# Another order of the levels on all engines of an audio tower, and no fill products on TensorE

## The chip, the cores and the metric

The kernel runs on one core of a Trainium2 chip. The metric is the device time of one execution in microseconds (us); the times of the kernel before are those of three runs and of one profiled execution.

## The reference

An audio tower in float32. The input is (16, 750, 64): 16 sequences of 750 samples in 64 channels. It is smoothed, strided by 4 to 180 tokens and projected to 256 features; then come a recurrent attention (a state of 16x16 for each of 16 heads, one step for each token), a mixture of 6 experts of which 2 count, an attention over heads and batch, and a product with a frequency matrix, each on a layer norm and added to the stream:

```python
h = _L0_tok_ref(x, ...)                      # smoothing, taps, projection, layer norm
h = h + _L0_attn_ref(_layernorm(h), ...)     # per token: s = s*w + (s.a) b + v k ; y = s.q
h = h + _L0_ffn_ref(_layernorm(h), ...)      # base + shared + 2 of 6 routed experts
h = h + _L1_attn_ref(_layernorm(h), ...)     # softmax attention, gated by head
h = h + _L1_ffn_ref(_layernorm(h), ...)      # ifft(fft(h) @ w) + bias, folded into one matrix
```

## The kernel before

The 180 tokens are worked in 6 chunks of 30 tokens (480 columns: 30 tokens by 16 sequences). For each chunk there are stages: `conv` (smoothing and taps), `light` (projection, two layer norms), `heavy` (all projections of the recurrent attention), `rest` and `early` (the Gram products of the chunk), `late` (the scan over the 30 tokens on the DVE, steps s1 to s29, with two halves joined by mid0 and mid1; then UQ0, UQ1, yq, st and the new state), `light_back` (group norm, Wo, router, experts) and `att` (the attention over heads and the result). A stage is a list of levels, one name each (lines 68 to 88).

The order of the levels is written out by hand in `ORDER` (line 92): one list of words, where `@3` says that the following levels are of chunk 3. `plan` (line 215) turns it into a list, and each engine runs through the whole list with `play` (line 231) and takes from it what it has in a level. So `ORDER` fixes the instruction order of TensorE, DVE, ScalarE (ACT), GpSimd (POOL) each; between engines only semaphores order the work. In the middle of the kernel three chunks are in work at once: att of chunk c-1, late and light_back of c, heavy and early of c+1, conv and light of c+2. For the attention's levels sc, p, e, z, t, av and o, the number is that of a tile of 128 columns.

`warm` (line 473) issues fills: products of the identity with 240 columns of the parameters, into a bank that is written anew behind it. Nobody reads them. `FILL` (line 195) says before which level and in which chunk, and how many; each is two passes on TensorE. In the code they stand before or behind one of the waits of their level. The largest are those before rk (1, 9, 4, 13, 16 and 8 in chunks 0 to 5), before Wo and base1 of chunk 5 (11 and 7), and before gn_mean and gn_var of chunk 0 (5 and 4). `centre` has 4 in the table, but its level doesn't call `warm`.

Lines that the prediction steps on: ss is line 662 on TensorE, g1 491, UQ 775 and 779, vp 486, am 495, result 982, G 792, gn_mean 799, gn_var 806, rk 688, GB and GK 695. On ACT: am_sb 1175, result_sb 1296 and 1297 and the four output DMAs 1301, G_sb 1225, gn_sq 1007, gn_std 1012 and 1014, aqe 1195. On the DVE: wm 1440, cum 1444, rn 1447, utok 1568, yq 1578, st 1581, sn 1587, gn_xc 1372, k2 1455, sa 1480 and 1482, rkp 1462, gated 1608. On POOL: mix0 1817, kmix 1820 and 1823, snew 1855, bw 1834, sq 1837, sk 1843. G waits for out_sb of the chunk before, gn_mean for G_sb and yq1, sa for bw and kkn, rkp for sk, GB0 for aqe, UQ0 for utok, UQ1 for yq0 and st0, g1 for rn, am1 for am_sb0, mix0 for am_sb1.

Of the kernel before, what the change touches and what calls it, by code (L numbers as in the profile page):

```python
# [58 lines left out]
def offsets(pack):  # L59
# [48 lines left out]
    norm @0 UQ0 yq0 @1 Pd g1_sb vp @0 st0 @1 v_sb kkn am0 am_sb0 @0 G_sb @1 am1 @0 UQ1 @1 am_sb1 mix0 kmix @0
    gn_mean yq1 st1 sn snew gn_xc gn_sq @1 bw k2 @0 gn_var @1 sq sa rk @0 gn_std @1 sk aqe rkp @0 gn_out bonus
    @1 GB0 pl gbm0 @0 gated @1 vt @0 Wo @1 rkv @0 h1 @1 gbe0 rkb GB1 gbm1 kt bt @0 ln2_mean @2 proj @0 ln2_xc @2  # L110
    proj_sb @1 gbe1 GK0 @2 ln0_sq @0 ln2_sq @2 ln0_var @1 gke0 AC0 @2 ln0_std @1 mt0 @2 ln0_affine @1 mt1 @2
    ln0_out @1 ace0 aco0 @2 ln1_mean @0 ln2_var @2 ln1_xc @1 GK1 @0 ln2_std ln2_out @2 ln1_sq @1 gke1 @0 router
# [10 lines left out]
    @1 s27 @3 taps6 @2 kkr1 @3 taps7 @0 ln4_xc @2 kk_sq1 r @3 conv_sb @0 ln4_sq @1 s28 @0 h_bias @2 wm r_sb @0
    ln4_var @2 cum ss @0 ln4_std @1 s29 @0 res_h0 @2 rn @0 res_h1 @2 ek @1 utok @2 g1 norm @1 UQ0 @0 ln4_out @2
    Pd @1 yq0 @2 g1_sb vp @1 st0 @2 v_sb kkn am0 @0 result @2 am_sb0 am1 @1 UQ1 @2 am_sb1 mix0 @0 result_sb @2
    kmix @1 G yq1 st1 G_sb sn snew gn_mean gn_xc gn_sq @2 bw k2 @1 gn_var @2 rk @1 gn_std @2 sq sa sk rkp aqe @1
    gn_out bonus @2 pl GB0 gbm0 @1 gated @2 vt @1 Wo @2 rkv @1 h1 @2 rkb gbe0 GB1 gbm1 kt bt @1 ln2_mean @3 proj
# [1854 lines left out]
```

## Time and profile before

| | us |
|---|---|
| median of 3 runs | 1234.36 |
| lowest, highest | 1229.84, 1248.07 |
| the profiled execution | 1235.11 |
| its span, first to last instruction | 1233.4 |
| mean granted TensorE clock | 0.902 |

The page of the profile gives the busy time of each engine over the span, and the same in 40 slices of 30.8 us (a digit is tenths). PE is TensorE's products, PEld its weight loads, which overlap them; PEclk is the granted TensorE clock, where 0.5 is 1.2 GHz and 1.0 is 2.4 GHz.

```profile
PE 1023.2 (83%) x19666; PEld 657.9 (53%) x19666; DVE 739.6 (60%) x1197; ACT 467.4 (38%) x663; POOL 180.1 (15%) x105
...
PE   6893768889989979989899989899888787677876
...
DVE  2323476475677485688475877556884846654242
ACT  2263523634315544326453446343265412012212
...
PEclk9986887989978989979999979999899999688877
```

### The profile page before, as it was taken

To read this page: it belongs to the slowest core of one execution; us is meant where nothing else is said; L and a number is where in the kernel's file an instruction comes from. 1 tells how busy PE (TensorE), PEld (TensorE's weight loads), DVE (VectorE), ACT (ScalarE), POOL (GpSimd) and SP (SyncE) were. 2 spreads that over 40 slices of the span, in tenths; PEclk is the share of its full clock that TensorE was granted. 3 is DMA by queue.
4 is the path that set the end of the run, shared out by engine and by line. 5 is a ranking of instruction groups with operands and counts; after the bars stand their busy time and mean duration, and the time that the engine had idled before them with its cause. 6 is when DMAs were issued, how large, how long until landed. Compare 5 with 4: busy or idle time off the path is not lost.

```text
span 1233.4 us, 41921 instructions
## 1 busy us (share of the span) xinstructions
PE 1023.2 (83%) x19666; PEld 657.9 (53%) x19666; DVE 739.6 (60%) x1197; ACT 467.4 (38%) x663; POOL 180.1 (15%) x105
## 2 busy tenths in 40 slices
PE   6893768889989979989899989899888787677876
PEld 5541534457565547465567465566545473553453
DVE  2323476475677485688475877556884846654242
ACT  2263523634315544326453446343265412012212
...
PEclk9986887989978989979999979999899999688877
...
## 3 DMA queue, kind: packets, MB, share of 16 engines
...
## 4 chain that ended last, share of the span: by engine, by line
PE 70%; DVE 10%; issue 8%; ACT 6%; POOL 6%; DMA 0%; SPq 0%; POOLq 0%; DVEq 0%; ACTq 0%
PE pp L486 9%; PE fz L695 7%; PE ff L495 5%; PE pp L481 5%; PE ff L486 5%; PE fz L710 3%; PE fz L576 3%; PE fz L706 3%; PE ff L491 3%; PE pp L894 2%; PE pp L942 2%; PE pp L924 2%; PE fz L754 2%; PE ff L481 2%; PE pp L982 2%
## 5 line engine op out<-in xcount | busy, mean ns | idle before, releaser
L1808 POOL TENSOR_TENSOR arena<-arena,XN 128x960 f32<-128x960 f32 x24 | 52.0, 2188 | 360.0 <-DVE arena L1418 360.0
...
L486 PE MATMUL pp<-xn,prm 128*128 128x480 f32 x192 | 86.4, 597 | 7.4 <-DVE xn L1377 7.4
L1560 DVE TENSOR_TENSOR PdE<-U,wkv 128x64 f32<-128x64 f32 (+13 forms) x168 | 84.3, 502 | 2.6
L1564 DVE TENSOR_REDUCE U<-PdE 128x32 f32<-128x64 f32 (+13 forms) x168 | 73.6, 438 | 5.8
L1578 DVE SCALAR_TENSOR_TENSOR Y_sb<-fz,meo,Y_sb 128x480 f32<-128x480 f32 x24 | 17.2, 718 | 94.6 <-PE fz L779 94.2
L710 PE MATMUL fz<-arena,wkv 30*32 30x120 f32 x1536 | 68.6, 260 | 0.9 <-DVE arena L1500 0.9
L486 PE MATMUL ff<-arena,prm 128*128 128x480 f32 x144 | 64.8, 588 | 4.1 <-ACT l_g L1160 2.9
L706 PE MATMUL fz<-arena,S 32*32 32x120 f32 x1280 | 61.8, 260 | 4.2 <-DVE arena L1500 4.2
L486 PEld LDWEIGHTS pp<-xn,prm 128*128 128x128 f32 x192 | 36.1, 197 | 52.8 <-issue 37.2
L695 PE MATMUL fz<-arena,U 32*32 32x120 f32 x1536 | 45.1, 273 | 22.9 <-ACT arena L1195 22.9
L1817 POOL TENSOR_TENSOR arena<-arena 128x960 f32<-128x960 f32 x6 | 13.3, 2210 | 340.7 <-ACT arena L1175 340.7
L1007 ACT ACTIVATE xcsq<-xcsq 128x480 f32<-128x480 f32 x48 | 27.7, 600 | 92.7 <-DVE xcsq L1372 92.6
L695 PEld LDWEIGHTS fz<-arena,U 32*32 32x32 f32 x1536 | 41.8, 110 | 34.6 <-issue 33.8
L775 PE MATMUL fz<-wkv,U_tok 30*32 30x92 f32 x1536 | 49.2, 247 | 7.0 <-issue 7.0
L491 PE MATMUL ff<-arena,prm 128*128 128x480 f32 (+2 forms) x96 | 49.3, 642 | 5.1 <-DVE arena L1410 2.6
L779 PE MATMUL fz<-wkv 30*32 30x32 f32 x1536 | 46.4, 193 | 7.6 <-issue 7.6
L576 PE MATMUL fz<-Xs,diag 128*64 128x240 f32 x384 | 48.6, 373 | 0.9 <-ACT Xs L1054 0.8
L495 PE MATMUL ff<-lwk,prm 16*128 16x480 f32 (+1 forms) x120 | 41.4, 669 | 7.7 <-ACT arena L1165 4.0
L779 PEld LDWEIGHTS fz<-wkv 30*32 30x32 f32 x1536 | 43.6, 109 | 6.7 <-issue 6.7
L495 PE MATMUL ff<-low,prm 32*128 32x480 f32 x96 | 31.4, 735 | 18.0 <-DVE arena L1418 15.2
L775 PEld LDWEIGHTS fz<-wkv,U_tok 30*32 30x32 f32 x1536 | 35.3, 110 | 18.3 <-issue 18.3
...
## 6 DMA issues: line engine op xcount, KB each, us to landing
...
```

Source lines behind the costliest of these rows:

```text
L481: last = mm(dst, w("ones256"), src[:, k, :], start=(i == 0), stop=(i == 1))
L486: last = mm(dst[:, h, :], w2(wt, k)[:, h * P:(h + 1) * P], src[:, k, :], start=(k == 0), stop=(k == 1))
L491: last = mm(dst, w2(wt, k), src[:, k, :], start=(k == 0), stop=(k == 1))
L495: return mm(dst, w(wt, rows, r0)[:, h * P:(h + 1) * P], src[r0:r0 + rows, :], start=True, stop=True)
L576: last = mm(acc[64 * g:64 * g + 64, :, :], diag[:, part, f, :], Xs[:, f, 8 * g:8 * g + 8, part:part + TC], start=(part == 0 and f == 0), s ...
L695: last = mm(fu[r, b, 0:120], keys[r, a * B + b, :], AQE[r, a * B + b, :, :], start=True, stop=True)
L706: mm(fu[r, b, 0:120], S0[r, a * B + b, :], AQE[r, a * B + b, :, :], start=True, stop=False, skip_group_check=True)
L710: last = mm(fu[r, b, 0:120], V_tok[k, a * B + b, :], GKs[k, b, :, :], start=(c == 0), stop=True, skip_group_check=True)
L775: mm(fu[r, b, 0:92], U_tok[k, a * B + b, :], GBt[k, a * B + b, :], start=True, stop=False, skip_group_check=True)
L779: last = mm(fu[r, b, 60:92], V_tok[k, a * B + b, :], K_tok[k, a * B + b, :], start=False, stop=True, skip_group_check=True)
L1560: tt_(prod.rearrange("p (e i) n -> p e i n", e=2), Ue[:, :, :, first:t + 1], M1p[:, :, t, first:t + 1].unsqueeze(2).broadcast_to([P, 2, HS ...
L1564: v.tensor_reduce(U[:, :, t], prod, AX, ALU.add).then_inc(s("u"), 1)
```

## The change

`FILL` becomes empty, so no fills are issued, and the wait that Wo of chunk 5 had with them (for b_rstd) goes. `ORDER` holds the same levels in another order; the lists of all four engines change. For the constants, the product of `centre` counts on `fold_ps` in place of a semaphore of its own, and the sum behind it on `centre` in place of `bp`; the counts that are waited for follow.

The main part of the order, for the stretch in which chunk 3 is in heavy (TensorE's own levels, before and after):

```text
before: 3:lo 1:W1 3:lo2_0 1:k 1:W2 3:lo2_1 1:q 3:lo2_2 1:hl 1:V1 3:lo2_3 1:V0 2:mid0 1:sc0 2:mid1 1:sc1
 4:smooth1 3:wa 1:sc2 3:k1 4:taps0 4:taps1 1:av0 3:z 1:sc3 1:av1 3:kp 4:taps2 1:av2 4:taps3 3:km0 4:taps4
 1:av3 1:Wo1 4:taps5 3:km1 1:ln4_mean 4:taps6 4:taps7 3:r 1:ln4_var 3:ss 1:res_h0 1:res_h1 3:g1 2:UQ0 3:vp
 3:am0 1:result 3:am1 2:UQ1 2:G 2:gn_mean 2:gn_var 3:rk 3:GB0 2:Wo 3:GB1 2:ln2_mean 4:proj 3:GK0
after:  3:lo 1:W1 1:k 1:W2 3:lo2_0 1:q 3:lo2_1 1:hl 1:V1 3:lo2_2 2:mid0 1:V0 3:lo2_3 1:sc0 2:mid1 4:smooth1
 1:sc1 3:wa 1:sc2 3:k1 1:av0 1:sc3 4:taps0 3:z 1:av1 4:taps1 4:taps2 3:kp 1:av2 4:taps3 3:km0 1:av3 4:taps4
 1:Wo1 4:taps5 4:taps6 4:taps7 3:km1 1:ln4_mean 3:r 1:ln4_var 3:ss 2:UQ0 3:g1 2:UQ1 3:vp 1:res_h0 3:am0
 1:res_h1 3:am1 1:result 2:G 2:gn_mean 2:gn_var 3:rk 3:GB0 2:Wo 3:GB1 2:ln2_mean 4:proj 3:GK0
```

On the DVE, s4 to s14 run without a tmp between them, the steps from s17 on come in fewer and longer groups, and the end of the scan is `s26 ln4_xc s27 s28 s29 utok wm cum rn yq0 st0 kkn ln4_out yq1 st1 sn k2 gn_xc sa rkp` where it was `s26 h3 s27 kkr1 ln4_xc s28 wm cum s29 rn utok ln4_out yq0 st0 kkn yq1 st1 sn gn_xc k2 sa rkp`. On POOL snew goes from behind kmix to ahead of mix0. On ACT, ln4_sq goes ahead of kk_sq1 and r_sb ahead of conv_sb; the rest of that stretch keeps its order. In chunk 0, z and km0 go ahead of two and of five groups of taps of chunk 1, and rk ahead of GB0. In the last chunk result of chunk 4 goes ahead of UQ0, and G ahead of UQ1.

The diff, its core (of the two orders, the lines of the start and those around UQ0 of chunk 3):

```diff
-    @0 smooth0 diag centre shift smooth_sb0 smooth1 smooth_sb1 taps0 taps1 taps2 taps3 taps4 taps5 taps6 taps7
-    conv_sb proj ln0_var fold_base proj_sb ln0_sq fold ln0_std ln0_out ln0_affine folds ln1_mean ln1_var ln1_xc
...
-    norm @3 UQ0 @2 ln4_out @4 Pd @3 yq0 @4 g1_sb vp @3 st0 @4 v_sb kkn am0 @2 result @4 am_sb0 am1 @3 UQ1 @4
-    am_sb1 mix0 @2 result_sb @4 kmix @3 G yq1 st1 G_sb sn snew gn_mean gn_xc gn_sq @4 bw k2 @3 gn_var @4 rk @3
-    gn_std @4 sq sa sk rkp aqe @3 gn_out bonus @4 GB0 pl gbm0 @3 gated @4 vt @3 Wo @4 rkv @3 h1 @4 rkb gbe0 GB1
...
+    @0 smooth0 diag centre shift smooth_sb0 smooth1 smooth_sb1 taps0 taps1 fold_base taps2 taps3 taps4 taps5
+    taps6 taps7 conv_sb proj proj_sb ln0_sq ln0_var fold ln0_std ln0_out ln0_affine folds ln1_mean ln1_xc ln1_sq
...
+    utok @2 ln4_std @4 wm @3 UQ0 @4 cum ek rn @3 yq0 @4 g1 norm @3 st0 @4 Pd kkn @3 UQ1 @2 ln4_out @4 g1_sb vp
+    @3 yq1 st1 @4 v_sb @3 sn @2 res_h0 @4 k2 am0 @2 res_h1 @4 am_sb0 am1 @2 result @4 am_sb1 mix0 @2 result_sb
+    @3 G @4 kmix @3 gn_mean G_sb @4 bw @3 gn_xc @4 sq @3 gn_sq gn_var @4 sa sk @3 gn_std @4 rkp aqe @3 gn_out @4
...
 FILL = {
-    "centre": (4, 0, 0, 0, 0, 0),
-    "ln1_mean": (2, 0, 0, 0, 0, 0),
-    "ln1_var": (1, 0, 0, 0, 0, 0),
-    "lo2_0": (3, 0, 0, 0, 0, 0),
-    "rk": (1, 9, 4, 13, 16, 8),
-    "G": (1, 0, 0, 0, 0, 0),
-    "gn_mean": (5, 0, 0, 0, 0, 0),
-    "gn_var": (4, 0, 0, 0, 0, 0),
-    "Wo": (0, 0, 0, 0, 0, 11),
-    "base1": (0, 0, 0, 0, 0, 7),
-    "W1": (2, 0, 0, 2, 0, 0),
-    "sc2": (0, 0, 0, 0, 3, 0),
-    "av0": (0, 0, 0, 0, 3, 0),
-    "sc3": (0, 0, 0, 0, 0, 1),
-    "ln4_var": (0, 0, 0, 0, 0, 1),
+
 }
 FILL = {(c, level): n for level, counts in FILL.items() for c, n in enumerate(counts) if n}
 
@@ -497,7 +484,7 @@
             def setup(c):
                 yield "centre"
                 pe.wait_ge(s("tok_in"), 16)
-                mm(pp[:, 1, 0:2], w("ones256"), w("b_proj"), start=True, stop=True).then_inc(s("centre_ps"), 1)
+                mm(pp[:, 1, 0:2], w("ones256"), w("b_proj"), start=True, stop=True).then_inc(s("fold_ps"), 1)
                 yield "fold"
                 pe.wait_ge(s("rest_in"), 16)
                 pe.wait_ge(s("setup_in"), 96)
@@ -1062,7 +1049,7 @@
                 H = Hf[c % 2]
                 yield "proj_sb"
                 if c == 0:
-                    act.wait_ge(s("centre"), 4)
+                    act.wait_ge(s("centre"), 5)
                 act.wait_ge(s("proj_ps"), 2 * c + 2)
                 upto(act, "xm", c * 4)
                 for h in range(2):
@@ -1340,9 +1327,9 @@
                 ts(cen[:, 0:1], cen[:, 0:1], 1.0 / D, None, ALU.mult).then_inc(s("centre"), 1)
                 dve.wait_ge(s("centre"), 2)
                 ts(wp, wp, cen[:, 0:1], None, ALU.subtract).then_inc(s("centre"), 1)
-                dve.wait_ge(s("centre_ps"), 1)
-                v.tensor_reduce(cen[:, 1:2], pp[:, 1, 0:2], AX, ALU.add).then_inc(s("bp"), 1)
-                dve.wait_ge(s("bp"), 1)
+                dve.wait_ge(s("fold_ps"), 1)
+                v.tensor_reduce(cen[:, 1:2], pp[:, 1, 0:2], AX, ALU.add).then_inc(s("centre"), 1)
+                dve.wait_ge(s("centre"), 4)
                 ts(bpc[:, :], w("b_proj"), cen[:, 1:2], None, ALU.subtract).then_inc(s("centre"), 1)
                 yield "fold_base"
                 dve.wait_ge(s("rest_in"), 16)
@@ -1351,7 +1338,7 @@
                     .then_inc(s("meo"), 1)
                 v.tensor_copy(RA[:, :, 0:96], wb("routed_A").rearrange("p (k n) -> p k n", k=2))
                 v.tensor_copy(RA[:, :, 96:102], wb("router_W").rearrange("p (k n) -> p k n", k=2))
-                dve.wait_ge(s("fold_ps"), 1)
+                dve.wait_ge(s("fold_ps"), 2)
                 v.tensor_copy(rb[:, :], pp[:, 0, 0:EXPERTS]).then_inc(s("prep"), 1)
                 for q in range(QUADS):
                     r, k = slice(32 * q, 32 * q + 32), slice(32 * q, 32 * q + 2)
@@ -1360,7 +1347,7 @@
                     v.tensor_copy(bvq[r, :, :], wb("bv")[r].rearrange("p (h c) -> p h c", h=2)[:, :, 32 * q:32 * q + 32])
                 for k in range(2):
                     v.tensor_copy(sig2[:, :, 8 * k:8 * k + 8], wb("sig", 64).rearrange("p (h n) -> p h n", h=2))
-                dve.wait_ge(s("fold_ps"), 2)
+                dve.wait_ge(s("fold_ps"), 3)
                 tt_(baseW[:, :, :], fold_ps, wb("base_W"), ALU.add).then_inc(s("baseW"), 1)
                 dve.wait_ge(s("meo"), 1)
                 dve.wait_ge(s("prep"), 1)
```

## Rows read from the trace of the kernel before

**Rows 1.** Stretches by GK0: start:end, length, busy PE, PEld, DVE, ACT, POOL, PEclk.

```profile
282.40:464.70 182.30, 161.94 (x3284) 103.75 (x3280) 121.65 (x194) 78.09 (x110) 29.40 (x16) 0.92 0.03 8
464.70:640.30 175.60, 160.37 (x3296) 104.02 (x3294) 121.84 (x194) 77.88 (x110) 29.38 (x16) 0.95 0.03 8
640.30:816.10 175.80, 160.18 (x3302) 104.12 (x3300) 122.02 (x194) 77.77 (x110) 29.41 (x16) 0.96 0.02 7
```

**Rows 2.** Line 476, the fills: count of passes, ns min/median/max, first and last start.

```profile
L476 PE MATMUL ff<-prm x114: 366/366/604, 37.4 to 966.4; 128*128 128x240 f32 x114
...
L476 PE MATMUL pp<-prm x80: 366/366/768, 163.3 to 1217.2; 128*128 128x240 f32 x80
```

**Rows 3.** Stretches around rk of chunk 2 and of chunk 4, columns as in rows 1.

```profile
442.30:452.40 10.10, 4.25 (x21) 1.90 (x24) 9.89 (x8) 6.03 (x7) 3.52 (x2) 0.66 0.01 2
...
785.00:807.00 22.00, 16.74 (x176) 11.74 (x174) 20.43 (x18) 9.78 (x11) 11.33 (x5) 1.00 0.03 8
```

**Rows 4.** Timeline of TensorE, gn_mean to GB0 of chunk 4: start, length, what [idle before].

```profile
787.45 1.88 PE L799 MATMUL pp<-Y_sb,prm 128*128 128x480 f32 x4 [1.06 <-ACT q L1225]
...
793.03 6.64 PE L476 MATMUL ff<-prm 128*128 128x240 f32 x32
...
800.70 1.88 PE L688 MATMUL ff<-arena,prm 128*128 128x480 f32 x4 [1.02 <-DVE arena L1462]
...
803.76 2.46 PE L695 MATMUL fz<-arena,U 32*32 32x120 f32 x88 [1.19 <-ACT arena L1195]
```

**Rows 5.** Timeline of ScalarE, am_sb1 to aqe.

```profile
779.34 1.21 ACT L1175 ACTIVATE arena<-ff,nab 128x480 f32<-128x480 f32 x2 [3.38 <-PE ff L495]
...
780.44 0.81 ACT L1296 ACTIVATE Out<-pp 128x768 f32<-128x768 f32 x1
...
781.54 2.71 ACTq L1301 DMA_DIRECT2D out<-Out  x4
...
786.43 0.97 ACT L1225 ACTIVATE q<-pp 128x960 f32<-128x960 f32 x1 [4.92 <-PE pp L792]
...
795.61 1.00 ACT L1014 ACTIVATE xcsq<-xcsq 128x960 f32<-128x960 f32 x1
...
799.50 4.12 ACT L1195 ACTIVATE arena<-arena,meo 128x960 f32<-128x960 f32 x4 [2.89 <-DVE arena L1482]
```

**Rows 6.** Timelines of POOL (snew, sk) and of the DVE (yq1).

```profile
788.25 1.91 POOL L1855 TENSOR_TENSOR S<-S,PL 128x1024 f32<-128x1024 f32 x1 [2.03 <-DVE S L1587]
...
795.24 3.13 POOL L1843 TENSOR_TENSOR U_tok<-arena 128x960 f32<-128x960 f32 x1
...
784.63 1.47 DVE L1578 SCALAR_TENSOR_TENSOR Y_sb<-fz,meo,Y_sb 128x480 f32<-128x480 f32 x2 [11.99 <-PE fz L779]
```

**Rows 7.** Timeline of TensorE, ss of chunk 4.

```profile
759.32 1.77 PE L662 MATMUL ff<-arena,prm 128*128 128x480 f32 x4
```

**Rows 8.** Timeline of the DVE, cum of chunk 4 and utok of chunk 3.

```profile
756.18 2.15 DVE L1444 TENSOR_TENSOR_SCAN arena<-arena 128x960 f32<-128x960 f32 x1
...
762.24 1.98 DVE L1568 STREAM_TRANSPOSE U_tok<-U 128x1024 f32<-128x1024 f32 x1
```

**Rows 9.** Timelines: am_sb1 and GB0 of chunk 1, GB0 of chunk 3.

```profile
242.79 1.21 ACT L1175 ACTIVATE arena<-ff,nab 128x480 f32<-128x480 f32 x2 [1.30 <-PE ff L495]
...
268.70 4.79 PE L695 MATMUL fz<-arena,U 32*32 32x120 f32 x128
...
627.95 3.48 PE L695 MATMUL fz<-arena,U 32*32 32x120 f32 x128 [1.19 <-ACT arena L1195]
```

**Rows 10.** Timeline of TensorE: fills of ln1_mean, chunk 0.

```profile
37.41 0.97 PE L476 MATMUL ff<-prm 128*128 128x240 f32 x4
```

**Rows 11.** Timelines: fills before sc2 (chunk 4), before Wo, and gated (chunk 5).

```profile
1065.42 2.77 PE L476 MATMUL pp<-prm 128*128 128x240 f32 x6 [1.53 <-DVE turns L1728]
...
1123.54 6.41 PE L476 MATMUL pp<-prm 128*128 128x240 f32 x22 [2.19 <-ACT xcsq L1014]
...
1127.02 1.16 DVE L1608 TENSOR_TENSOR xn<-q,xcsq 128x960 f32<-128x960 f32 x1
```

More of the change, by code:

```diff
@@ L108 @@
[L108 to L112, printed above, removed]
@@ L123 @@
[L123 to L127, printed above, removed]
@@ L173 @@
-    ln4_mean @4 s27 @5 r kkr1 @3 ln4_xc @5 kk_sq1 @3 ln4_sq @4 s28 @3 h_bias @5 wm @3 ln4_var @5 r_sb cum ss @3
-    ln4_std @4 s29 @3 res_h0 res_h1 @5 ek rn @4 utok @5 g1 norm @4 UQ0 @3 ln4_out @5 Pd @4 yq0 @5 g1_sb vp @4
-    st0 @5 v_sb kkn am0 @3 result @5 am_sb0 am1 @4 UQ1 @5 am_sb1 mix0 @3 result_sb @5 kmix @4 G yq1 st1 G_sb sn
-    snew gn_mean gn_xc gn_sq @5 bw k2 @4 gn_var @5 sq sa rk @4 gn_std @5 sk rkp aqe @4 gn_out bonus @5 GB0 pl
-    gbm0 @4 gated @5 vt @4 Wo @5 rkv @4 h1 @5 rkb gbe0 GB1 gbm1 kt bt @4 ln2_mean ln2_xc @5 gbe1 GK0 @4 ln2_sq
@@ new lines @@
+    taps0 @0 s19 @1 k1_sb @0 snew @1 z z_sb @2 taps1 @1 z_abs @0 s20 @2 taps2 @1 z_log kp @0 s21 s22 s23 s24 @2
+    taps3 @1 k_sb @0 s25 @1 km0 kkr0 @2 taps4 @1 mk_sb0 lsig @2 taps5 taps6 @1 kk_sq0 @0 s26 @1 km1 ld @0 s27 @2
+    taps7 @1 r kkr1 mk_sb1 @0 s28 s29 @1 kk_sq1 r_sb @0 utok @1 ss @2 conv_sb @1 wm @0 UQ0 @1 cum ek rn @0 yq0
+    @1 g1 norm @0 st0 @1 Pd kkn @0 UQ1 @1 g1_sb vp @0 yq1 st1 @1 v_sb @0 sn @1 am0 am_sb0 am1 @0 gn_mean @1
+    am_sb1 mix0 @0 G_sb @1 kmix @0 gn_xc gn_sq @1 bw @0 gn_var @1 k2 sq sa @0 gn_std @1 sk rkp aqe @0 gn_out @1
@@ new lines @@
+    taps6 @3 kkr0 @4 taps7 @1 h3 @3 km1 @1 ln4_mean @3 lsig kkr1 ld r @2 s26 @1 ln4_xc @3 mk_sb1 @2 s27 @1
+    ln4_sq @2 s28 @3 kk_sq1 @1 ln4_var @3 r_sb @2 s29 @4 conv_sb @2 utok @3 ss @1 h_bias ln4_std @3 wm @2 UQ0 @3
+    cum ek rn @2 yq0 @3 g1 norm @2 st0 @3 Pd kkn @2 UQ1 @1 ln4_out @3 g1_sb vp @2 yq1 st1 @3 v_sb @2 sn @1
+    res_h0 @3 k2 am0 @1 res_h1 @3 am_sb0 am1 @1 result @3 am_sb1 mix0 @1 result_sb @2 G @3 kmix @2 gn_mean G_sb
+    @3 bw @2 gn_xc @3 sq @2 gn_sq gn_var @3 sa sk @2 gn_std @3 rkp aqe @2 gn_out @3 rk @2 bonus @3 pl GB0 gbm0
@@ new lines @@
+    ek rn @4 yq0 @5 g1 norm @4 st0 @5 Pd kkn @4 UQ1 @3 ln4_out @5 g1_sb vp @4 yq1 st1 @5 v_sb @4 sn @3 res_h0 @5
+    k2 am0 @3 res_h1 @5 am_sb0 am1 @3 result @5 am_sb1 mix0 @3 result_sb @4 G @5 kmix @4 gn_mean G_sb @5 bw @4
+    gn_xc @5 sq @4 gn_sq gn_var @5 sa sk @4 gn_std @5 rkp aqe @4 gn_out @5 rk @4 bonus @5 pl GB0 gbm0 rkv @4
+    gated @5 vt @4 Wo h1 @5 rkb gbe0 GB1 gbm1 kt @4 ln2_mean ln2_xc @5 gbe1 GK0 @4 ln2_sq @5 bt snew @4 ln2_var
+    @5 gke0 AC0 @4 ln2_std @5 mt0 aco0 mt1 @4 ln2_out @5 ace0 @4 router @5 gke1 GK1 @4 base1 router_max @5 AC1
```

157 lines of the change are left out of this document (79 added, 78 removed).

## The prediction

> **What bounds the kernel now.** I read the profile in four steps. First the table by stretches, cut where the first product of GK0 starts in each chunk (line 695, second group) [rows 1]. Such a period lasts 182.3, 175.6 and 175.8 us, and TensorE is busy in 160 of the 176. So in the middle of the kernel TensorE is the bound; what is not its work are some 15 us of gaps, the products of the fills, and stretches at the lower clock. The stretch from 282.4 has PEclk 0.92 and the one from 640.3 has 0.96: four hundredths less at 182 us are 14.6 us more at half rate, which cost 7.3 us if all of it were work, and the period is 6.5 us longer. So the clock is worth about half of the time spent at the lower level, and nothing else differs between these periods.
>
> Second, the rows of the fills, line 476 [rows 2]: 194 passes. Most stand where TensorE would wait: the 32 before rk of chunk 4 end at 799.67 and TensorE then still waits 1.02 us for the DVE [rows 4]. Removing them frees no time there.
>
> Third, the clock with and without them [rows 3]. In chunk 2 only 8 passes stand before rk, and in the 10.1 us behind them TensorE is busy for 4.25 and the clock is 0.66, that is 6.8 us at 1.2 GHz. Around rk of chunk 4, with its 32 passes, it is 1.00, 2.4 GHz.
>
> Fourth, the rows around am1 to GB0 of chunk 4 [rows 4 to 6], because the new order changes most there. Before: am1 ends at 779.3 (am_sb1 starts on it), POOL does mix0 and kmix until 786.2, then waits for the DVE's sn and does snew (788.25, 1.91 us) before bw, sq and sk, which end at 798.4; aqe waits for the DVE's sa until 799.50 and runs to 803.62 and GB0 starts at 803.76. The DVE stood idle 11.99 us before yq1, since UQ1 came late on TensorE.
>
> **The change part by part.**
>
> *Late part of the scan, in each of chunks 2 to 5.* UQ0, g1 and UQ1 move ahead of vp; res_h0, res_h1 and result move behind them, result even behind am1. wm, cum and rn go behind utok on the DVE. The work of TensorE ahead of UQ0 is the old one, without res_h and g1, so TensorE gets there when ss ends, 761.1 [rows 7]. The DVE: wm (1.15) and cum (2.15) leave its path to utok, but ln4_xc comes some 2 us later, since taps6 and taps7 (16 passes) now stand before ln4_mean and stood behind it, and s27, s28 and s29 (3.7 us) are queued behind it. I get s29 at 760.3 and utok (1.98) at 762.3 [rows 8]. TensorE waits 1.3 us. Then UQ0 5.0, g1 1.8, 0.5 of waiting for yq0 and st0, UQ1 5.3, vp 3.5, res_h0 1.0, am0 1.1, res_h1 1.0 (each as long as the same level took in this period of before), 0.4 for am_sb0, am1 1.1: am1 ends at 782.9, that is 3.6 later than before. It has done UQ1 in place of result, 1.6 us more work.
>
> From am1 on, before: 779.34 to 803.76, 24.4 us. After: snew stands before mix0 and is off POOL's path, so sk ends 15.2 us behind am1 and not 19.1. But another chain is now longer. result 3.7, result_sb 1.1, the issue of four output DMAs on the ACT queue 2.7, G_sb 1.0 (all [rows 5]), gn_mean 1.9, from there to the end of gn_std 7.3 (789.33 to 796.61), aqe 4.1, and 0.4 of handing over: 22.2 us. Also gn_xc now stands before sa on the DVE, so sa is queued behind gn_mean; it still ends about 17 us behind am1, just before gn_std. GB0 starts at 805.0 where it was 803.8: **+1.2 us a chunk, +4.8 for four.** This cost can be off by 3 us a chunk either way: 0 wait for utok and a DMA issue that G_sb doesn't feel would be -3; both waits doubled would be +3. I take the middle, as each term has a row.
>
> *Chunk 1.* No result stands in the way there. UQ0 can start at 223.1 and am1 ends near 244.1 (it was 242.8 [rows 9]). Behind it mix0 and kmix take 6.9, bw 2.2, sa 6.0, aqe 4.1, handing over 0.2: GB0 at 263.7 and not 268.7. **-5.0** (bounds -8 and 0).
>
> *The rest of the middle.* In lo to ss TensorE has only one gap that comes from a product of another engine, 0.97 us before W1, and both orders keep it; the other gaps of 0.5 to 1.5 us are issue. The DVE now does s4 to s14 in one run before tmp0; tmp0 ends near 698.4 and lo2_1 is wanted at 699.1, so it is covered, by 0.7 us. wa, sc2 and k1 come out where they were. I put 0; with the cover gone it is 1 us a chunk. SP's loads move with smooth1 and lie under the rest, 0.
>
> *Start.* z and km0 of chunk 0 go ahead of taps of chunk 1 (five groups of taps stood between), which shortens the chain of chunk 0 by some 3 us; the 4 fill passes ahead of ln1_mean (0.8 us, its input was ready) go [rows 10]. **-3.8** (bounds -0.8 and -6). The shared semaphores of the constants cost nothing.
>
> *Fills that stood in the way.* Before Wo of chunk 5 they run until 1129.95 though gated is ready at 1128.2: 1.5. Before sc2 of chunk 4 they come behind the wait, and the DVE sat idle 1.3 us. One more before sc3 of chunk 5: 0.7 [rows 11]. **-3.5.** The 14 before base1 only filled a wait for hw.
>
> *End.* result goes ahead of UQ0 in the last chunk; UQ1 then ends later, yq1 about **+1.0**.
>
> *The clock.* Now all of chunks 1 to 5 have an empty stretch of about 11 us in 18 before GB0, like chunk 2 before, whose 6.8 us at half rate lay 4 us in work: 2 us. Chunks 1 and 2 paid that already. Chunk 3 lost its 3.4 us under the fills, chunk 4 none. I take 2.0 for chunks 3 and 4, 0.5 for 5, and 2.5 for Wo to hT of the last chunk: **+7.0** (bounds 0 and 30).
>
> A rule of the Trainium skill speaks against this change: TensorE: Matmul & The Clock Gate, section "Why this matters for your kernels", advises to keep TensorE busy without a break and warns of gaps between bursts of matmuls. The trace agrees [rows 3]; by this rule alone every chunk would pay more than today and the sum would be on the slow side.
>
> **Sum.** +4.8 - 5.0 + 0 - 3.8 - 3.5 + 1.0 + 7.0 = +0.5 us. The profiled execution has a span of 1233.4 and took 1235.1; the median of the three runs is 1234.4, 0.7 below it. 1235.1 + 0.5 = 1235.6, so **1236 us**: no difference that a measurement of this kernel can tell, which is about 2%, 24.7 us.
>
> **The rivals.**
> *The clock falls and stays down (slower).* Place: gn_mean to GK0 of chunks 1 to 5, and Wo to ln3 of the last. Price: GB0 of chunk 1 took 4.79 us where chunk 3 took 3.48 [rows 9]; dense products double. If it stays low over GB0, Wo, GB1 and proj, that is 1.3 + 3.5 + 1.3 + 1 = 7 us a chunk, and some 8 at the end: 5 x 5 + 8 - 7 = +26, 1262 us. It decides from 5 us a chunk above my 2. For it: chunk 2. Against: there the clock was back after 6.8 us.
> *The chain is shorter than I say (faster).* If G_sb waits for nothing and utok is in time, snew off POOL's path counts in full: 3.9 us in four chunks, 5 in chunk 1, 3.8 + 3.5 elsewhere and no loss of clock: 1236 - 16 - 5 - 7 = 1208. For it: POOL and sa are the chain that ended last between 784 and 804. Against: the four DMA issues stand on the queue before G_sb.
> *The new order only trades.* Both orders keep TensorE full and idle moves from place to place: 1236 plus or minus 10, the same as mine and counted with it.
>
> **How the numbers follow.** My case 0.72, spread 1222 to 1252 by the bounds of the steady chunks (12 us) and of chunk 1 and start. Clock rival 0.18. Fast rival 0.10. The range goes to 1214, most of the way to the fast rival, and to 1260 towards the slow one, leaving out under 2 in 10. Faster by 2% (below 1209.7) 0.10, within 2% 0.73, slower (above 1259) 0.17.
>
> **What would show it.** Line 476 gone; the idle of the DVE before yq1 (11.99 us) gone; PE idle before UQ0 of 1 to 2 us on utok; G_sb starting right behind the DMA issues; snew ahead of mix0; sa starting on gn_xc and not on bw; PEclk near 0.85 in the 20 us before GB0 in all chunks; periods of 177 to 180 us. I am wrong if these periods are under 172 us or over 183, or if the start to the first GK0 (139.4) moves by more than 6 us.

## The result, and the profile after

| | before | after |
|---|---|---|
| median of 20 executions, us | 1234.51 | 1242.99 |
| lowest, highest, us | 1226.86, 1248.07 | 1233.49, 1263.18 |
| the profiled execution, us | 1235.11 | 1250.73 |
| its span, us | 1233.4 | 1249.0 |
| its mean granted clock | 0.902 | 0.887 |

The ratio is 1.0064, with a 95% interval of 1.004 to 1.0088: the changed kernel is some 8 us slower, which is less than the 2% of a class of its own. A ratio compares the executions that lie within 1.5% of the fastest one of their kernel; where a single one lies far below the rest it reads low, so a median stands beside each. The profiled execution of after is 7.7 us above its median, and I read it beside a second profile of the same kernel (a_same, below).

The busy times of the page, its slices and its clock:

```profile
PE 1008.6 (81%) x19472; PEld 630.6 (50%) x19472; DVE 725.5 (58%) x1197; ACT 469.1 (38%) x663; POOL 173.1 (14%) x105
...
PE   7783759769999779989699898699978797685775
...
DVE  2323477465768355877466676657775656754242
...
ACT  2253514543436353436453246443255412021121
...
PEclk8887878879989989989999889999789999687787
```

TensorE is busy for 14.6 us less (the fills were worth more, and what is left ran slower), the DVE for 14 less, and the span is 15.6 us longer. The three periods that answer to [rows 1], in the same columns:

```profile
281.70:464.50 182.80, 159.89 (x3270) 101.29 (x3270) 116.69 (x194) 78.39 (x110) 27.84 (x16) 0.94 0.03 8
...
464.50:641.80 177.30, 156.41 (x3270) 99.03 (x3270) 118.43 (x194) 78.48 (x110) 27.87 (x16) 0.96 0.03 8
...
641.80:822.40 180.60, 159.39 (x3272) 101.05 (x3270) 118.53 (x194) 78.38 (x110) 27.87 (x16) 0.92 0.02 7
```

182.8, 177.3 and 180.6 us where it was 182.3, 175.6 and 175.8. (Both sets of cuts lie 1 to 2 us ahead of the first product of GK0 in the trace; the lengths are the same.) The stretch that the prediction followed most closely, am1 to GB0 with chunk 4 in heavy, on TensorE [rows 4]:

```profile
788.06 3.72 PE L969 MATMUL pp<-dftM,xn 128*128 128x256 f32 x16
...
792.95 1.88 PE L779 MATMUL pp<-l_g,prm 128*128 128x480 f32 x4 [1.17 <-ACT Out L1284]
...
796.71 1.88 PE L786 MATMUL pp<-Y_sb,prm 128*128 128x480 f32 x4 [1.89 <-ACT q L1212]
...
800.58 1.88 PE L793 MATMUL pp<-xcsq,prm 128*128 128x480 f32 x4 [1.98 <-DVE xcsq L1359]
...
805.81 3.33 PE L675 MATMUL ff<-arena,prm 128*128 128x480 f32 x4 [3.36 <-DVE arena L1449]
...
810.02 3.48 PE L682 MATMUL fz<-arena,U 32*32 32x120 f32 x128 [0.88 <-ACT arena L1182]
```

and on ScalarE [rows 5] and GpSimd [rows 6]:

```profile
788.17 1.21 ACT L1162 ACTIVATE arena<-ff,nab 128x480 f32<-128x480 f32 x2 [1.26 <-PE ff L482]
...
791.82 0.81 ACT L1283 ACTIVATE Out<-pp 128x768 f32<-128x768 f32 x1 [2.43 <-PE pp L969]
...
792.93 2.72 ACTq L1288 DMA_DIRECT2D out<-Out  x4
...
795.69 0.97 ACT L1212 ACTIVATE q<-pp 128x960 f32<-128x960 f32 x1 [2.79 <-PE pp L779]
...
804.87 1.00 ACT L1001 ACTIVATE xcsq<-xcsq 128x960 f32<-128x960 f32 x1
...
805.78 4.10 ACT L1182 ACTIVATE arena<-arena,meo 128x960 f32<-128x960 f32 x4
```

```profile
783.92 1.91 POOL L1842 TENSOR_TENSOR S<-S,PL 128x1024 f32<-128x1024 f32 x1 [60.75 <-DVE S L1574]
...
789.47 2.21 POOL L1804 TENSOR_TENSOR arena<-arena 128x960 f32<-128x960 f32 x1 [3.63 <-ACT arena L1162]
...
800.11 2.22 POOL L1830 TENSOR_TENSOR U_tok<-arena 128x960 f32<-128x960 f32 x1
```

snew (783.92) now lies ahead of mix0 (789.47) and costs nothing. aqe (805.78) starts as gn_std (804.87 and 1.00 us) ends, with no idle time before it: not sa but the chain result, result_sb, DMA issues, G_sb, gn_mean, gn_var, gn_std sets it. That is the chain that the prediction named, and am1 (it ends at 788.06) to GB0 (810.02) is 21.9 us where it forecast 22.2.

### The profile page after: what moved, and what is told of

It reads as the page before. It is cut to its first block, busy times and chain, and to the rows that moved or that the text cites. A ratio compares the mean times of both kernels' runs of the same rounds, so it can differ in the third digit from the quotient of the medians.

```text
span 1249.0 us, 41538 instructions
## 1 busy us (share of the span) xinstructions
PE 1008.6 (81%) x19472; PEld 630.6 (50%) x19472; DVE 725.5 (58%) x1197; ACT 469.1 (38%) x663; POOL 173.1 (14%) x105
## 4 chain that ended last, share of the span: by engine, by line
PE 70%; DVE 9%; ACT 8%; issue 8%; POOL 4%; DMA 0%; SPq 0%; POOLq 0%; DVEq 0%; ACTq 0%
PE pp L473 9%; PE fz L682 7%; PE ff L482 5%; PE ff L473 5%; PE pp L468 5%; PE fz L563 3%; PE fz L697 3%; PE fz L762 3%; PE ff L478 3%; PE fz L693 3%; PE pp L881 3%; PE ff L468 2%; PE pp L929 2%; PE pp L911 2%; PE fz L741 2%
## 5 line engine op out<-in xcount | busy, mean ns | idle before, releaser
L1795 POOL TENSOR_TENSOR arena<-arena,XN 128x960 f32<-128x960 f32 x24 | 48.8, 2056 | 378.6 <-DVE arena L1405 378.6
L1008 ACT ACT_TABLE_LOAD x57 | 73.1, 1283 | 70.3 <-DVE hl L1693 16.7
L1547 DVE TENSOR_TENSOR PdE<-U,wkv 128x64 f32<-128x64 f32 (+13 forms) x168 | 74.6, 444 | 4.2
L473 PE MATMUL ff<-arena,prm 128*128 128x480 f32 x144 | 66.0, 600 | 7.8 <-ACT l_g L1147 3.0
L1842 POOL TENSOR_TENSOR S<-S,PL 128x1024 f32<-128x1024 f32 x6 | 11.5, 1912 | 413.7 <-DVE S L1574 413.7
L762 PE MATMUL fz<-wkv,U_tok 30*32 30x92 f32 x1536 | 49.1, 245 | 17.6 <-issue 15.1
L478 PE MATMUL ff<-arena,prm 128*128 128x480 f32 (+2 forms) x96 | 52.8, 681 | 9.7 <-DVE arena L1397 8.5
L1442 DVE TENSOR_TENSOR arena<-arena 128x960 f32<-128x960 f32 x6 | 18.5, 3080 | 64.2 <-POOL arena L1810 64.2
L762 PEld LDWEIGHTS fz<-wkv,U_tok 30*32 30x32 f32 x1536 | 38.0, 109 | 28.4 <-issue 22.3
L1487 DVE TENSOR_TENSOR arena<-fz,causal 128x1920 f32<-128x1920 f32 x12 | 25.9, 2158 | 42.2 <-PE fz L682 42.2
L675 PE MATMUL ff<-arena,prm 128*128 128x480 f32 x24 | 19.6, 964 | 35.7 <-DVE arena L1449 35.7
```

What stands on the lines that cost most here:

```text
L473: last = mm(dst[:, h, :], w2(wt, k)[:, h * P:(h + 1) * P], src[:, k, :], start=(k == 0), stop=(k == 1))
L478: last = mm(dst, w2(wt, k), src[:, k, :], start=(k == 0), stop=(k == 1))
L762: mm(fu[r, b, 0:92], U_tok[k, a * B + b, :], GBt[k, a * B + b, :], start=True, stop=False, skip_group_check=True)
L1008: nc.scalar.preload_act_table_set(name)
L1547: tt_(prod.rearrange("p (e i) n -> p e i n", e=2), Ue[:, :, :, first:t + 1], M1p[:, :, t, first:t + 1].unsqueeze(2).broadcast_to([P, 2, HS ...
```

## How the time is split

For each kernel I cut its trace at the first product of ss, the end of am1, the first product of GB0 and the first of GK0, and split each piece in three: time in which TensorE has no product, half of the busy time that lies at the lower clock (what 1.2 instead of 2.4 GHz costs), and the rest of the busy time. Sums over the span of one profiled execution, and the mean clock over all executions:

| kernel | span | idle | cost of the low clock | work | mean clock, all executions |
|---|---|---|---|---|---|
| before | 1233 | 210 | 86 | 938 | 0.900 (35) |
| b_nofill | 1227 | 247 | 82 | 898 | 0.888 (12) |
| b_late | 1252 | 244 | 111 | 897 | 0.887 (12) |
| a_lateold | 1229 | 241 | 85 | 903 | 0.892 (12) |
| after | 1249 | 240 | 106 | 903 | 0.889 (20) |
| a_same | 1249 | 243 | 102 | 904 | 0.891 (12) |
| a_fill | 1247 | 209 | 94 | 944 | 0.900 (12) |

The low-clock cost of one execution moves by some 5 to 10 us by chance (the start, up to ss of chunk 0, is the same in after and a_lateold, and it cost 10.3 and 5.6), so what follows rests on medians and on local lengths that several traces share. The profiled executions of after, a_same and b_late took 5 to 10 us more than the median of their kernel, that of b_nofill took 5 us less and was the fastest of its twelve.

Even so the table says one thing plainly. Among the kernels without fills, idle time and work together are 1144 us in b_nofill and in a_lateold, and 1144, 1147 and 1141 in after, a_same and b_late: the same. What sets the last three apart is the cost of the low clock, 102 to 111 us against 82 and 85. The same split from the first product of ss to the first of GK0, chunks 1 to 5 together:

| kernel | length | idle | cost of the low clock | work |
|---|---|---|---|---|
| b_nofill | 292.8 | 72.5 | 14.0 | 206.3 |
| a_lateold | 296.7 | 76.4 | 13.7 | 206.5 |
| after | 307.0 | 78.7 | 19.9 | 208.3 |
| a_same | 313.2 | 80.8 | 24.2 | 208.2 |
| b_late | 312.0 | 75.5 | 29.1 | 207.4 |

Of the 16 us that the new late part is longer here, 10.5 are the low clock, 4 idle time and 1.5 work. In a usual execution the low clock's share is smaller than in these three profiles; the medians below leave 11 to 17 us for the whole late part.

And the local lengths, mean of three profiles each (old late part: before, b_nofill, a_lateold; new: after, a_same, b_late), us:

| | chunk 1 | 2 | 3 | 4 | 5 | sum |
|---|---|---|---|---|---|---|
| ss to am1's end, old | 19.1 | 20.3 | 21.9 | 20.2 | 20.3 | 101.8 |
| the same, new | 23.7 | 25.5 | 24.4 | 23.7 | 25.2 | 122.5 |
| am1's end to GB0, old | 25.3 | 24.8 | 24.7 | 24.3 | 24.9 | 124.1 |
| the same, new | 21.0 | 25.1 | 23.5 | 23.1 | 22.9 | 115.6 |
| both, new less old | +0.2 | +5.4 | +1.2 | +2.4 | +2.9 | +12.2 |

## The experiments

Each was timed in 5 rounds; the number of its executions and of those of before that ran beside it is given with the medians. In the kernels whose name begins with b the order is that of before, with a that of the changed kernel, with l that of a_lateold.

### The fills alone: b_nofill, and both halves of them

```diff
 FILL = {
-    "centre": (4, 0, 0, 0, 0, 0),
...
-    "ln4_var": (0, 0, 0, 0, 0, 1),
 }
```

> The order of the kernel before, FILL empty: the fills are the only difference. Theory 1 (the fills bought clock, the order is worth a few us): half-rate time rises from 244 to about 285 us as in the changed kernel, and the time is 1.005 to 1.015 of before (+6 to +18 us). Theory 2 (the fills bought nothing, the later am1 costs the time): 0.997 to 1.002, since the fills before Wo, sc2 and sc3 stood in the way for 3.5 us. The prediction had +7.0 for the clock and -3.5 for the fills that stood in the way, +3.5 together: 1.003.

Measured: 1233.86 us (12) against 1238.76 (35), ratio 0.9946 (0.9916 to 0.9976). Taking the fills out makes the kernel of before faster, by 5 to 7 us. The whole span of before and of b_nofill, in the columns of [rows 1]:

```profile
0.00:1233.40 1233.40, 1023.23 (x19666) 657.87 (x19666) 739.64 (x1197) 467.37 (x663) 180.14 (x105) 0.90 0.04 13
```

```profile
0.00:1226.90 1226.90, 980.16 (x19472) 615.55 (x19472) 741.75 (x1197) 467.50 (x663) 180.04 (x105) 0.89 0.04 13
```

TensorE is busy for 43 us less and the time falls by 6.5: 37 of the 43 became idle time, so the fills lay in waits, as the prediction said. The clock is where it failed. Over all executions its mean fell from 0.900 to 0.888, so the fills did hold it up. But in the two traces the time at 1.2 GHz grew from 242 to 265 us (the expectations count 244 for before, with a record that runs past the end of the span) while the busy time in it fell from 171 to 165: what the fills kept at 2.4 GHz were mostly the fills themselves and the waits around them, not the work. The low clock cost 82 us without fills and 86 with them. As b_nofill's trace is of its fastest execution, this says "about the same" and not "less"; that no 7 us were lost rests on the medians. Idle time and work together fell by 3 us. The rule of the Trainium skill that the prediction weighed (the page TensorE: Matmul & The Clock Gate, section "Why this matters for your kernels") holds for the mean granted clock of these executions, 0.900 with fills and 0.888 without; the section gives no price for a gap, and here filling the gaps won nothing.

To see which fills cost the 6 us, the table in two halves:

(b_rkfill keeps the row of rk and drops the others; b_otherfill drops this one row)

```diff
 FILL = {
-    "rk": (1, 9, 4, 13, 16, 8),
```

> Order of before, only its fills before rk (51 of the 97). The run without any fill had 0.9946 of before, against a forecast of 1.003. If the cost of the fills is that some stand behind the wait that they should cover (Wo, sc2, sc3, lo2_0, W1: some 5 us), and those before rk are hidden: as without any, 0.993 to 0.997. If the fills before rk also bought clock: below 0.993. If they cost: 0.998 to 1.000.

> Order of before, the fills before rk taken out and the other 46 kept: the mirror of the run before. Serial cost: 0.999 to 1.001. If the fills before rk are what costs: 0.994 to 0.996.

Measured: b_rkfill 1237.04 us (12) against 1237.24 (29), 0.9998 (0.9967 to 1.0029); b_otherfill 1237.19 against 1237.24, 1.0013 (0.9981 to 1.0046). Neither half gives the gain of taking out both, and at plus or minus 0.3% two halves of 3 us each can't be told from one of 6. That the fills cost something stands; which of them did is open. The 3.5 us of the prediction (Wo, sc2, sc3) are inside that and not shown.

### The fills in the new order: a_fill, a_fit

a_fill has the table of before. a_fit has this one:

```diff
 FILL = {
-
+    "rk": (0, 16, 8, 8, 8, 8),
+    "Wo": (0, 0, 0, 0, 0, 8),
 }
```

> The order of the changed kernel with the FILL table of before. Theory 1: the clock comes back, half-rate time near 245 us, 0.994 to 1.000 of before. Theory 2: the order's loss stays, and those fills that no longer fit their waits (32 passes before rk of chunk 4, where the wait is now 3.4 us) come on top: 1.007 to 1.015.

> The order of the changed kernel with fills only before rk (16 in chunk 1, 8 in chunks 2 to 5, sized by its waits of 7.5 and 3.4 us there) and 8 before Wo of chunk 5. Theory 1 in its local form (a wait costs the clock of the stretch right behind it): the products rk and GB0 run at 2.4 GHz again, some 1.5 to 2 us a chunk, 0.995 to 1.000 of before. If the low clock of the changed kernel comes from elsewhere (the 20 us around V0 and sc0 of each chunk): no more than 3 us better than the changed kernel, 1.003 to 1.006.

Measured: a_fill 1247.65 us (12) against 1238.76 (35), 1.0010 (0.9968 to 1.0051), where the median is 9 us above before and one execution of 1229.8 pulls the ratio down; a_fit 1237.33, 0.9992 (0.9962 to 1.0022), while the changed kernel itself (a_same) has 1.0044 (1.0008 to 1.0081). The old table gives nothing in the new order, as it gave nothing in the old one. Fills cut to the new waits may give a few us: 1237.3 lies 1.4 us below its before, and a_same 7.9 us above its own, but the intervals touch. In a_fit's trace am1 to GB0 isn't shorter (20.5, 24.4, 21.9, 23.4, 23.6 us in chunks 1 to 5), so if this is a gain, the place that the expectation named is not where it comes from. Over the whole span its trace has 89 us of low-clock cost, where after and a_same have 106 and 102, so a gain through the clock is not excluded; it isn't shown either.

### The late part alone: a_same, a_lateold, b_late

a_lateold keeps the order of the changed kernel and puts the levels from r to GK0 into the relative order of before (chunk 4 shown, TensorE's and a few of the others); b_late is the mirror, on b_nofill.

```diff
- 4:ss 3:utok 4:wm 3:UQ0 4:cum 4:rn 4:g1 3:UQ1 4:vp 2:res_h0 4:am0 2:res_h1 4:am1 2:result 3:G
+ 4:wm 4:cum 4:ss 2:res_h0 4:rn 2:res_h1 3:utok 4:g1 3:UQ0 4:vp 4:am0 2:result 4:am1 3:UQ1 3:G
```

> The changed kernel itself, so that the others of this call can be compared with it on one chip: 1.005 to 1.008 of before. Its half-rate cost (half of the busy time at the lower clock) was 106 us in the profiled execution, where four kernels with parts of the change had 82 to 94; if that is chance, it is below 95 here and the periods are those of the order alone.

> The order of the changed kernel, no fills, but in chunks 1 to 5 the levels from r to GK0 stand in the relative order of before on every engine (UQ0 behind res_h and g1, UQ1 behind am1, result ahead of am1, wm and cum ahead of utok, snew behind sn, gn_xc ahead of k2). Prediction's term (the late part costs +1.2 a chunk, gives 5.0 in chunk 1): 0 us against the changed kernel, 1.006 of before. Theory 2 (the late part is what the change loses by): am1 ends 20 us behind the start of ss instead of 25, and the time falls by 5 to 10 us, to 0.998 to 1.002.

> The mirror of the run with the late part of before: order of before without fills (0.9946), but from r to GK0 in chunks 1 to 5 the order of the changed kernel. If the late part is what costs: ss to am1 24 to 25 us instead of 20, am1 to GB0 22 instead of 24.5, +2 a chunk and more through the clock, 1.000 to 1.006. Rival (the late part costs only along with the new order ahead of it, lo to km1): 0.994 to 0.998.

Measured: a_same 1245.87 us (12) against 1237.95 (35), 1.0044 (1.0008 to 1.0081); a_lateold 1229.97 (12) against 1238.76 (35), 0.9923 (0.9888 to 0.9959); b_late 1243.90 (12) against 1237.95, 1.0043 (1.0017 to 1.0068). Against before, the late part is worth 7.9 + 8.8 = 16.7 us in the new order and 5.9 + 4.9 = 10.8 in the old one, both slower, and the local lengths say 12.2 up to GB0. a_same and a_lateold ran on two chips, each beside its own executions of before, so each side of such a sum carries an interval of about 4 us. This is the whole loss: everything else in the change (start, middle, end, fills) gains 8.8 us, and a_lateold is faster than both kernels.

Where the 12.2 us lie: ss to am1 is 20.7 us longer over five chunks, and am1 to GB0 only 8.5 shorter. On TensorE in chunk 2 of after, UQ0 to UQ1, the rows with idle time:

```profile
401.94 0.36 PE L762 MATMUL fz<-wkv,U_tok 30*32 30x92 f32 x8 [0.90 <-issue]
...
407.12 0.23 PE L766 MATMUL fz<-wkv 30*32 30x32 f32 x5 [1.72 <-issue]
...
407.53 1.88 PE L478 MATMUL ff<-arena,prm 128*128 128x480 f32 x4
...
409.91 0.36 PE L762 MATMUL fz<-wkv,U_tok 30*32 30x92 f32 x8 [0.50 <-DVE wkv L1568]
...
413.24 0.27 PE L762 MATMUL fz<-wkv,U_tok 30*32 30x92 f32 x2 [1.65 <-issue]
...
416.69 0.27 PE L762 MATMUL fz<-wkv,U_tok 30*32 30x92 f32 x2 [1.48 <-issue]
```

UQ0 waits 0.90 us, until utok is done (the DVE ends it at 401.72). Inside UQ0 there is a stall of 1.72 us and inside UQ1 two, 1.65 and 1.48, for which the profile names no releaser. Before, the same products of that chunk had one stall each:

```profile
415.45 0.18 PE L779 MATMUL fz<-wkv 30*32 30x32 f32 x1 [1.11 <-issue]
...
431.83 0.25 PE L779 MATMUL fz<-wkv 30*32 30x32 f32 x3 [1.36 <-issue]
```

Over chunks 1 to 5 these stalls add up to 11.2 us before and to 19.2 in after, 16.7 in a_same and some 16 in b_late. The two strings, of 256 small passes each, stood 9 to 10 us apart, with vp, am and result between; now they are 2.3 us apart with only g1 between.

The trace does hold what these stalls go with. The page of after lists the DMA queues with packets, MB and share, and one of them brings instructions:

```profile
q8 instruction: 153, 2.51, 0.8%
```

Its packets are all of 16 KB, one for each 255 of TensorE's 38944 products and weight loads, and a string of 256 products with as many weight loads needs two of them in 5 us. Laid beside the packets' own times, the stalls of 1.72, 1.65 and 1.48 us end 1.45, 1.25 and 1.36 us after a packet has ended. Of all waits of TensorE over 0.6 us without a releaser, 38 of 41 in after and 36 of 37 in before end 1.2 to 1.6 us after one, where chance would give 6 in 100; the other three of after are UQ0's for utok. So these are in all likelihood waits for instructions; no run changed the number of instructions alone to test it. Over the whole span they come to 52 us in after, 48 in a_same and 52 in b_late, and to 49 in before, 53 in b_nofill and 46 in a_lateold. What two strings side by side wait more, other places wait less, and over the span this is no loss that the late part makes.

And am1 to GB0 of chunk 2 in after:

```profile
424.12 1.07 PE L482 MATMUL ff<-lwk,prm 16*128 16x480 f32 x4 [0.41 <-ACT arena L1162]
425.13 3.72 PE L969 MATMUL pp<-dftM,xn 128*128 128x256 f32 x16
...
430.01 1.88 PE L779 MATMUL pp<-l_g,prm 128*128 128x480 f32 x4 [1.17 <-ACT Out L1284]
...
434.38 3.35 PE L786 MATMUL pp<-Y_sb,prm 128*128 128x480 f32 x4 [2.49 <-ACT q L1212]
...
440.07 2.87 PE L793 MATMUL pp<-xcsq,prm 128*128 128x480 f32 x4 [2.33 <-DVE xcsq L1359]
...
443.47 2.22 PE L675 MATMUL ff<-arena,prm 128*128 128x480 f32 x4 [0.53 <-DVE arena L1449]
...
450.51 1.87 PE L682 MATMUL fz<-arena,U 32*32 32x120 f32 x41 [4.82 <-ACT arena L1182]
```

gn_mean takes 3.35 us and gn_var 2.87, where at 2.4 GHz each takes 1.88, and both are now on the chain that aqe waits for. Before the clock fell TensorE had waited 0.41 and 1.17 us, and 2.49 as it fell. This stretch took 25.3 us where the same one took 21.9 in chunks 3 to 5. The low clock reaches further, too: GB0 to GK0 in chunks 1 to 5 carries 2.4 us of it in after, 8.7 in a_same and 9.7 in b_late, against 2.3 in b_nofill and 1.8 in a_lateold.

### Which move it is: l_uq0, a_uq1late, a_result, l_snew

```diff
 # l_uq0, on a_lateold: UQ0 behind ss; wm, cum, rn behind utok
- 4:wm 4:cum 4:ss 3:s29 2:res_h0 4:rn 2:res_h1 3:utok 4:g1 3:UQ0 4:vp
+ 4:ss 3:UQ0 3:s29 2:res_h0 2:res_h1 3:utok 4:wm 4:cum 4:rn 4:g1 4:vp
 # a_uq1late, on the changed kernel: UQ1 behind am1, result ahead, snew behind sn
- 3:UQ1 4:vp 3:yq1 3:st1 3:sn 2:res_h0 4:k2 4:am0 2:res_h1 4:am1 2:result 3:G
+ 4:vp 2:res_h0 4:k2 4:am0 2:res_h1 2:result 4:am1 3:UQ1 3:G 3:yq1 3:st1 3:sn 3:snew
 # a_result, on the changed kernel
- 4:am1 2:result
+ 2:result 4:am1
 # l_snew, on a_lateold
- 3:sn 3:snew
+ 4:sk 3:snew
```

> The kernel with the late part of before (0.9923), with UQ0 ahead of res_h0, res_h1 and g1, and wm, cum and rn behind utok, as the changed kernel has them; UQ1, result and snew stay old. The wait of UQ0 for utok (0.9 us in the changed kernel) is then the only new wait: ss to am1 21 instead of 20.3, and the time 0.992 to 0.996. If UQ0's early place is the cause of the loss: 1.000 or more.

> The changed kernel, with UQ1 back behind am1, result back ahead of it, and snew behind sn on GpSimd; UQ0 ahead of g1, and wm, cum and rn behind utok stay. If the early UQ1 is the cause: ss to am1 is 20 to 21 us again, am1 to GB0 24 to 25, and the time 0.993 to 0.999 of before. If the early UQ0 or wm and cum behind utok are: no more than 3 us better than the changed kernel.

Measured: l_uq0 1228.55 us (12) against 1237.24 (29), 0.9951 (0.9918 to 0.9983): 8.7 us below before by the medians, as a_lateold is 8.8 below. So UQ0 ahead of g1 and wm, cum and rn behind utok cost nothing that can be measured (ss to am1 21 to 22 us in chunks 2 to 5). a_uq1late: 1242.79 us (12) against 1237.95 (35), 1.0031 (1.0005 to 1.0057), only 3 us below a_same, though ss to am1 fell to 22.3, 22.3, 22.3 and 21.4 us in chunks 2 to 5. That is outside the 0.993 to 0.999 expected if the early UQ1 were the cause, but the run isn't a clean test: it made a wait of its own, on the DVE and GpSimd in chunk 4:

```profile
788.05 1.16 DVE L1441 TENSOR_TENSOR arena<-arena 128x960 f32<-128x960 f32 x1 [17.13 <-POOL arena L1809]
...
791.25 1.42 DVE L1573 SCALAR_TENSOR_TENSOR S<-wkv,meo,S 128x512 f32<-128x512 f32 x2
```

```profile
792.74 1.91 POOL L1841 TENSOR_TENSOR S<-S,PL 128x1024 f32<-128x1024 f32 x1 [4.72 <-DVE S L1573]
```

k2 stood ahead of yq1 there and waits for kmix, so yq1, st1 and sn queue behind it, snew waits 4.72 us for sn, and am1 to GB0 became 26.7 us. With l_uq0 this leaves the cause in the group UQ1 ahead of vp, result behind am1, and what follows from them, by exclusion; no run shows which of these moves it is.

> The changed kernel with result back ahead of am1 in chunks 2 to 5 (it stands directly behind it). The chain result, result_sb, four DMA issues, G_sb, gn_mean ... gn_std, which the prediction took for the one that sets aqe, starts 1 us earlier, and the other one (am_sb1, mix0, kmix, bw, sq, sa) starts 3.7 us later. In the changed kernel sa ended 1.3 us before aqe began, so the second chain must now be the later one by 1.4 us net: am1 ends 29 us behind ss, am1 to GB0 20.5, +2.3 a chunk, 1.010 to 1.015. If the first chain were the only one that counts: -1 a chunk, 1.001 to 1.004.

Measured: 1255.91 us (6) against 1237.24 (29), 1.0141 (1.0086 to 1.0195). The size is as expected, +2.2 us a chunk from ss to GB0 in chunks 2 to 5 against after, but not for the expected reason. On ScalarE and TensorE in chunk 4:

```profile
795.10 3.57 PE L779 MATMUL pp<-l_g,prm 128*128 128x480 f32 x4 [2.30 <-ACT Out L1284]
...
799.73 3.57 PE L786 MATMUL pp<-Y_sb,prm 128*128 128x480 f32 x4 [1.06 <-ACT q L1212]
...
805.29 3.57 PE L793 MATMUL pp<-xcsq,prm 128*128 128x480 f32 x4 [1.99 <-DVE xcsq L1359]
```

```profile
811.27 1.00 ACT L1001 ACTIVATE xcsq<-xcsq 128x960 f32<-128x960 f32 x1
...
812.18 4.10 ACT L1182 ACTIVATE arena<-arena,meo 128x960 f32<-128x960 f32 x4
```

aqe still starts as gn_std ends. G, gn_mean and gn_var each take 3.57 us instead of 1.88: without result behind am1, TensorE has 4 us less work in that stretch of chunk 4 beside the same idle time (9.4 us, 9.3 in after), and the chain's own products run at 1.2 GHz. Over am1 to GB0 of chunks 2 to 5 the low clock costs 17.9 us, against 7.7 in after and 7.1 in a_same. That the missing work made the clock fall is argued from these rows; the profiled execution is also the longest of the six (1259.87 us).

> The late part of before in the order of the changed kernel (it had 0.9923), with one level moved: snew goes behind sk on GpSimd, where the new state is still in time for the next products. If GpSimd's chain mix0, kmix, snew, bw, sq, sk is what sets GB0 there, sk ends 3.9 us earlier, gn_std (2.8 us ahead of sa's end) is the next to be waited for, and each chunk gains 2 to 3 us: am1 to GB0 22 instead of 25, 0.982 to 0.987. If snew was hidden: 0.990 to 0.995.

Measured: 1232.65 us (12) against 1237.95 (35), 0.9963 (0.9930 to 0.9996), 5.3 below before where a_lateold was 8.8 below: no gain. sk does end 16.2 us behind am1 instead of 18.3, but gn_var ends 3.0 later, 1.5 of it because it runs at the low clock (3.43 us, not 1.88). The DVE in chunk 4, in l_snew and in a_lateold, st1 and sn in one row, and under that of l_snew GpSimd's bw and sq beside it:

```profile
785.86 4.24 DVE L1573 SCALAR_TENSOR_TENSOR S<-wkv,meo,S 128x512 f32<-128x512 f32 x2
```

```profile
786.89 2.65 POOL L1820 TENSOR_TENSOR arena<-arena 128x960 f32<-128x960 f32 x1
789.51 2.49 POOL L1823 TENSOR_TENSOR arena<-arena,PdE 128x960 f32<-128x960 f32 x1
```

```profile
779.88 2.29 DVE L1572 SCALAR_TENSOR_TENSOR S<-wkv,meo,S 128x512 f32<-128x512 f32 x2
```

While GpSimd works on bw and sq, the same two operations of the DVE take 4.24 us instead of 2.29. In a_lateold kmix still ran beside the first of them (until 780.96); with GpSimd waiting all the time they take 1.42 (a_uq1late, above). So a part of what snew freed on GpSimd was lost on the DVE, and the rest went into the clock: over chunks 1 to 5, am1 to GB0 has 5.6 us less idle time in l_snew than in a_lateold and 6.7 us more of low-clock cost (one trace each, that of l_snew 8 us above its median).

## Why the prediction was right or wrong

The change was to cost +0.5 us and costs 8.5. That 1236 us forecast and 1243 measured lie so near is luck in part: two terms were wrong in opposite directions. The 2% that the prediction took for the limit of a measurement is also too wide; 20 executions each tell 0.6%.

**The clock, +7.0, and the fills in the way, -3.5.** Together +3.5; taking out the fills measured -4.9 us by the medians (b_nofill), so the two were 8.4 us too high. The step that failed is the price of a stretch without fills: it took the 6.8 us at half rate in chunk 2 [rows 3] and put them under work in chunks 3 and 4. The traces show about the same low-clock cost without fills as with them (82 and 86 us), and 3 us less of idle time and work, so the -3.5 may stand and the clock is what was too high.

**The late part, +4.8 in chunks 2 to 5 and -5.0 in chunk 1.** Measured +10.8 and +16.7 in two orders: this is the term that was mis-sized, by 11 us or more. Its waits were right piece by piece: UQ0 waits 0.9 us for utok in chunks 2 to 4 (1.3 said), am1 later, snew off the path, the chain through result and G_sb in its place, 21.9 us from am1 to GB0 in chunks 3 to 5 of after (22.2 said; 23.3 to 24.2 in a_same and b_late). What it put at nothing without a reason is the low clock of this part. The traces with the new late part have no more idle time and work than those with the old one, and 17 to 28 us more of low-clock cost. I had priced the low clock only in the term of the fills and on the work behind GB0, and not on the products of the chain itself, gn_mean and gn_var first.

By place, two lengths were off. ss to am1 was to grow by 3.6 in each of four chunks and 1.3 in chunk 1, 15.7 in all, and grew by 20.7; the stalls inside UQ0 and UQ1, which [rows 4 to 6] don't show and which I took over at their old length, grew by 5 to 8 us there, though they are made up for elsewhere. And am1 to GB0 was to shrink by 2.2 in each of four chunks and 6.4 in chunk 1, 15.2 in all, and shrank by 8.5. In chunk 1 the sum from am1 on left out am_sb1 (1.1 us), and the 26.0 us that it started from held more low clock than the other two profiles (25.0).

**Start, middle and end, -3.8 + 0 + 1.0 = -2.8.** a_lateold less b_nofill is this part by itself: -8.8 + 4.9 = -3.9 us. The sum is right, within what can be measured; its largest term is not borne out. The start up to the first GK0 was to be 3.8 us shorter. It is 2.1 longer in after and in a_same: 2.2 less idle time and work in after, and 4.3 more of the low clock. In a_lateold, where the start is the same, it is 0.8 shorter.

**The rivals.** "The clock falls and stays down" did not come at its price: it was to cost 7 us a chunk, and GB0 to GK0 took 12.4 to 15.1 us in after in chunks 1 to 5 and up to 16.2 in a_same, against 12.4 to 14.7 before, with at most 2.9 us of low-clock cost in a chunk. But more work at the low clock is what the change loses by: 20 and 17 us in the traces of after and a_same against that of before, and an estimated 11 us in a usual execution (the 8.5 of the medians and 2.5 by which idle time and work are less), where 7 were forecast, and for another reason. "The chain is shorter" was refuted by the same rows that bore out the G_sb chain, and l_snew shows that even without that chain snew off the path brings nothing.

**Signs that it named.** Line 476 gone, the DVE's 11.99 us before yq1 gone (4.57 now), G_sb behind the DMA issues, snew ahead of mix0, sa starting on gn_xc: as said. sa's second half ends 1.4 us before aqe starts: the chains are nearly level, as said. PEclk in the 20 us before GB0 was to be near 0.85 in all chunks and is 0.59, 0.83, 0.91, 0.91 and 0.91 in chunks 1 to 5 of after. The periods were to be 177 to 180: they are 182.8, 177.3 and 180.6 in after, and 179.3, 186.2 and 179.1 in a_same, where one is over the 183 at which the prediction called itself wrong. And one reading was wrong though nothing hangs on it: the periods of [rows 1] do differ in something else than the clock, in the fills before rk, 8 passes in the first and 32 in the last.
